# A rebuilt graph network kernel: transposed inputs from the host, scores from a centred vector, low halves on GpSimd

### Which function is being tuned?

```python
A = (adj != 0).astype(x.dtype)
h = x
for i in range(3):                                   # 16 graphs: h is 512 x 128
    m = jnp.einsum('bnd,de->bne', h, weight[i])
    aggr = jnp.einsum('bst,bsd->btd', A, m)
    gi = aggr @ w_ih.T + b_ih
    gh = h @ w_hh.T + b_hh
    r = sigmoid(i_r + h_r); z = sigmoid(i_z + h_z); n = tanh(i_n + r * h_n)
    h = (1.0 - z) * n + z * h
x = layernorm(x + h)
h = jnp.einsum('bnf,fo->bno', x, W)
s1 = h @ a1
s2 = h @ a2
e = leaky_relu(s1[:, :, None] + s2[:, None, :], negative_slope=0.2)
att = softmax(where(adj > 0, e, -9e15), axis=1)
x = layernorm(x + elu(jnp.einsum('bij,bjo->bio', att, h)))
```

### What was edited?

The kernel is rewritten around the same pipeline with the same lag of three graphs.

- The host hands over x and adj also transposed (xT, adjT), all weights transposed in one array and all vectors as columns. TensorE no longer turns x or the weights; adjT is a second load of 1 MB for each graph, and xT one of 256 KB.
- For the next aggregation TensorE turns the full fp32 state once (four transposes), and the halves are made from the turned state (high on ScalarE, low on VectorE), where before it turned both halves (eight transposes).
- s1 and s2 are dot products of the un-normalised sum y1 with a centred vector (W a minus its mean), times the inverse deviation: GpSimd multiplies (128x1024), VectorE sums over the rows and scales. One set of four transposes spreads s1 over the partitions. The x1 transposes, the s1 product, the s1 remainder and the score and mask matmuls on TensorE are gone.
- The mask (now from adjT, made on GpSimd) is added by VectorE as it reads the spread s1, with the minimum taken in the same instruction; ScalarE applies the leaky ReLU with s2 as bias (Prelu, in SBUF) and the exponential.
- The low halves of the state, of xT and of x are made on GpSimd, four subtractions of 128x512 for each graph that were VectorE's.
- The first normalisation moves from VectorE to ScalarE; some buffers of the GRU cell are PSUM banks, written in place; the attention's buffers are doubled.
- All iterations are unrolled with one order for each engine, with no loop and no orders of their own for the beginning and the end.

The order of each engine is new. TensorE, in iteration t: message z (t-1, layer 0), times_w (attention t-4), hidden n (t-2, layer 2), turn_h3 (t-3), aggregate and the gates of layer 2, spread_s1, aggregate and gates of layer 1, aggregate and gates of layer 0, turn_h (t-1, layer 1), attend (t-3).

```diff
 @block.gpsimd
+    def root(b, which):
+        g = attention(b)
+        pool.wait_ge(var_made[which], b + 1)
+        nc.gpsimd.tensor_tensor(g.var_eps[:, which, :], g.mv[:, which, :, 1], eps[:, :], ALU.add)\
+            .then_inc(eps_added[which], 1)
+        nc.gpsimd.tensor_tensor(g.minus_mean[:, which, :], g.mv[:, which, :, 0], minus_one[:, :], ALU.mult)\
+            .then_inc(mean_negated[which], 1)
+        pool.wait_ge(eps_added[which], b + 1)
+        nc.gpsimd.tensor_tensor(g.rstd[:, which, :], g.var_eps[:, which, :], minus_half[:, :], ALU.pow)\
+            .then_inc(rstd_made[which], 1)
+        pool.wait_ge(mean_negated[which], b + 1)
+        pool.wait_ge(rstd_made[which], b + 1)
+        nc.gpsimd.tensor_tensor(g.shift[:, which, :], g.minus_mean[:, which, :], g.rstd[:, which, :],
+                                ALU.mult).then_inc(shift_made[which], 1)
+    def products(b):
+        g = attention(b)
+        pool.wait_ge(y1_made, b + 1)
+        if b == 0:
+            pool.wait_ge(wa_mid_made, 2)
+        nc.gpsimd.tensor_tensor(
+            g.prod[:, :, :, :],
+            g.y1[:, :, :].rearrange("p (o s) d -> p o s d", o=1).broadcast_to([P, 2, NT, D]),
+            wa_mid[:, :, :].rearrange("p w (o d) -> p w o d", o=1).broadcast_to([P, 2, NT, D]),
+            ALU.mult).then_inc(prod_made, 1)
+    def make_off(b):
+        g = attention(b)
+        pool.wait_ge(adjT_loaded, 16 * (b + 1))
+        if b >= 2:
+            pool.wait_ge(masked, NT * (b - 1))
+        nc.gpsimd.tensor_scalar(g.off[:, :, :], adjT_in[:, :, :], 0.0, -BIG, ALU.is_le, ALU.mult)\
+            .then_inc(off_made, 1)
+    def low_x(g):
+        pool.wait_ge(x_hi_made, g + 1)
+        nc.gpsimd.tensor_tensor(as_nat(nat_lo[g % RING][:, :]), x_nat[:, :, :],
+                                as_nat(nat_hi[g % RING][:, :].bitcast(f32)), ALU.subtract)\
+            .then_inc(x_lo_made, 1)
+    def low_h(g, k):
+        pool.wait_ge(h_hi_made, SPLITS[g, k] + 1)
+        nc.gpsimd.tensor_tensor(hT_lo[g % RING][:, :], hT[g % RING][(k + 1) % 2][:, :],
+                                hT_hi[g % RING][:, :].bitcast(f32), ALU.subtract).then_inc(h_lo_made, 1)
...
 @block.tensor
-    def to_nat(t, k):
...
-        for part, src_T in ((0, hT_hi), (1, hT_lo)):
-            for s in range(NT):
-                last = nc.tensor.transpose(p_turn[:, part * N + s * P:part * N + (s + 1) * P],
-                                           src_T[:, k + 1, s * P:(s + 1) * P], ident_r[:, :])
-        last.then_inc(nat_turned, 1)
-    def turn_x(t):
...
-        for s in range(NT):
-            last = nc.tensor.transpose(p_xT[:, s * P:(s + 1) * P], x_nat[:, s, :], ident[:, :])
-        last.then_inc(xT_turned, 1)
-    def turn_x1(b):
...
-        for s in range(NT):
-            last = nc.tensor.transpose(g.gat[:, s * P:(s + 1) * P], g.x1[:, s, :], ident[:, :])
-        last.then_inc(x1T_turned, 1)
-    def s1_product(b):
...
-        split_product(g.gat[:, :], wa1_hi[:, :], wa1_lo[:, :], g.x1T_hi[:, :], g.x1T_lo[:, :], True, True)\
-            .then_inc(s1_done, 1)
-    def s1_remainder(b):
...
-        nc.tensor.matmul(g.gat[:, :], minus_eye_r[:, :], g.s1_parts[:, :], start=False, stop=True,
-                         skip_group_check=True).then_inc(s1_less_hi, 1)
-    def score(b, j):
...
-        dst = g.scores[j % 2]
-        nc.tensor.matmul(dst, two_rows_r[:, :], g.s1_parts[:, :], start=True, stop=False)
-        for s in range(NT):
-            last = nc.tensor.matmul(dst[:, s * P:(s + 1) * P],
-                                    off[:, b % RING, s, j * P:(j + 1) * P], mask_eye[:, :],
-                                    start=False, stop=(s == NT - 1))
-        last.then_inc(score_done, 1)
+    def turn(dst, src):
+        for s in range(NT):
+            last = nc.tensor.transpose(dst[:, s * P:(s + 1) * P], src[:, s * P:(s + 1) * P], ident[:, :])
+        return last
+    def spread_s1(b):
+        g = attention(b)
+        pe.wait_ge(s12_made, b + 1)
+        if b >= 1:
+            pe.wait_ge(yT_kept, b)
+        for s in range(NT):
+            last = nc.tensor.transpose(p_gat[:, s * P:(s + 1) * P],
+                                       g.s12[:, 0, s:s + 1].broadcast_to([P, P]), ident[:, :])
+        last.then_inc(s1_spread, 1)
...
 @block.scalar
-    def keep_nat(t, k):
-        act.wait_ge(nat_turned, turn(t, k) + 1)
-        nc.scalar.activation(h_nat[:, k + 1, :, :],
-                             p_turn[:, :].bitcast(f32).rearrange("p (h n) -> p h n", h=2), ACT.Identity)\
-            .then_inc(nat_kept, 1)
-    def keep_xT(t):
-        act.wait_ge(xT_lo_made, t + 1)
-        if not is_int(t) or t >= 1:
-            act.wait_ge(d_made, slot(t - 1, 0) + 1)
-        nc.scalar.activation(hT[:, 0, :], p_xT, ACT.Identity).then_inc(xT_kept, 1)
-    def relu_tile(b, j):
-        g = attention(b)
-        act.wait_ge(s2_made, b + 1)
-        act.wait_ge(score_done, NT * b + j + 1)
-        if j >= 2:
-            act.wait_ge(nege_made, NT * b + j - 1)
-        nc.scalar.activation(g.relu4[:, j % 2, :], g.scores[j % 2], ACT.Relu,
-                             bias=g.s2x4[:, j:j + 1], scale=4.0).then_inc(relu_done, 1)
+    def high_nat(g, k):
+        act.wait_ge(nat_turned, SPLITS[g, k] + 1)
+        nc.scalar.activation(nat_hi[g % RING][:, :], p_nat[:, :], ACT.Identity).then_inc(nat_hi_made, 1)
+    def normalize(b, which, dst, src):
+        g = attention(b)
+        act.wait_ge(rstd_made[which], b + 1)
+        act.wait_ge(shift_made[which], b + 1)
+        for s in range(NT):
+            last = nc.scalar.activation(dst[:, s, :], src[:, s, :], ACT.Identity,
+                                        bias=g.shift[:, which, s:s + 1], scale=g.rstd[:, which, s:s + 1])
+        return last
+    def leaky(b, j):
+        g = attention(b)
+        act.wait_ge(masked, NT * b + j + 1)
+        act.wait_ge(s12_made, b + 1)
+        nc.scalar.activation(g.prob[:, j, :], g.prob[:, j, :], ACT.Prelu, bias=g.s12[:, 1, j:j + 1],
+                             alpha=1.0 / ALPHA).then_inc(leaky_done, 1)
+    def exp_tile(b, j):
+        g = attention(b)
+        act.wait_ge(neg_max_made, b + 1)
+        act.wait_ge(leaky_done, NT * b + j + 1)
+        nc.scalar.activation(g.prob[:, j, :], g.prob[:, j, :], ACT.Exp, bias=g.neg_max[:, j:j + 1], scale=-ALPHA,
+                             accum_out=g.col_sum[:, j:j + 1]).then_inc(exp_done, 1)
...
 @block.vector
-    def split_h(t, k):
-        nc.vector.tensor_tensor(hT_lo[:, k + 1, :], hT[:, k + 1, :], hT_hi[:, k + 1, :].bitcast(f32),
-                                ALU.subtract).then_inc(h_lo_made, 1)
-    def make_off(b):
-        nc.vector.tensor_scalar(off[:, b % RING, :, :], adj_in[:, :, :], 0.0, None, ALU.is_le)\
-            .then_inc(off_made, 1)
-    def normalize(b):
-        g = attention(b)
-        for s in range(NT):
-            last = nc.vector.tensor_scalar(g.x1[:, s, :], g.y1[:, s, :], g.mv[:, 0, s, 0:1],
-                                           g.rstd[:, 0, s:s + 1], ALU.subtract, ALU.mult)
-        last.then_inc(x1_made, 1)
-    def split_x1T(b):
-        g = attention(b)
-        nc.vector.tensor_tensor(g.x1T_lo[:, :], g.gat[:, :], g.x1T_hi[:, :].bitcast(f32), ALU.subtract)\
-            .then_inc(x1T_lo_made, 1)
-    def make_s2(b):
-        g = attention(b)
-        for s in range(NT):
-            last = nc.vector.tensor_tensor_reduce(s2_junk[:, s, :], g.x1[:, s, :], wa2x4[:, :], 1.0, 0.0,
-                                                  ALU.mult, ALU.add, g.s2x4[:, s:s + 1])
-        last.then_inc(s2_made, 1)
-    def neg_e_tile(b, j):
-        g = attention(b)
-        nc.vector.tensor_tensor_reduce(g.neg_e[:, j % 2, :], g.scores[j % 2], g.relu4[:, j % 2, :],
-                                       -ALPHA, 3e38, ALU.add, ALU.min, g.neg_max[:, j:j + 1])\
-            .then_inc(nege_made, 1)
+    def make_t1(g, k):
+        dve.wait_ge(hn_kept, PLACE[g, k] + 1)
+        dve.wait_ge(r_tanh, PLACE[g, k] + 1)
+        nc.vector.scalar_tensor_tensor(t1[:, :], p_r[:, :], 1.0, hn[:, :], ALU.add, ALU.mult)\
+            .then_inc(t1_made, 1)
+    def make_h(g, k):
+        n = gate_bank(g, k)
+        dve.wait_ge(e_made, PLACE[g, k] + 1)
+        if k == 0 and g >= RING:
+            dve.wait_ge(h3_turned, g - RING + 1)
+        nc.vector.scalar_tensor_tensor(hT[g % RING][(k + 1) % 2][:, :], n[:, :], 0.5,
+                                       hT[g % RING][k % 2][:, :], ALU.mult, ALU.add).then_inc(h_made, 1)
+    def low_nat(g, k):
+        dve.wait_ge(nat_hi_made, SPLITS[g, k] + 1)
+        nc.vector.tensor_tensor(nat_lo[g % RING][:, :], p_nat[:, :], nat_hi[g % RING][:, :].bitcast(f32),
+                                ALU.subtract).then_inc(nat_lo_made, 1)
+    def sum_dots(b):
+        g = attention(b)
+        dve.wait_ge(prod_made, b + 1)
+        nc.vector.tensor_reduce(g.dots[:, :, :], g.prod[:, :, :, :], AX.X, ALU.add).then_inc(dots_made, 1)
+    def scale_dots(b):
+        g = attention(b)
```

(254 more changed lines are left out.)

1461 lines of the change are left out of this document (348 added, 1113 removed).

### What did one profiled run look like?

One profiled execution on the slowest core, in us unless ns is written; L12 is line 12 of the kernel. 1 busy time (PEld: TensorE's weight loads), 2 busy tenths in 40 slices (PEclk: granted clock), 3 DMA queues, 4 the chain that ended last, 5 costly groups with the idle time before them and its releaser, 6 DMA issues.

```text
span 509.1 us, 8612 instructions
## 1 busy us (share of the span) xinstructions
PE 472.5 (93%) x2357; PEld 355.1 (70%) x2357; DVE 432.8 (85%) x1169; ACT 389.7 (77%) x711; POOL 69.9 (14%) x108
## 2 busy tenths in 40 slices
PE   6699799999999999999999999999999999987681
PEld 4477687777778687777778787877777787745341
DVE  4577688989999998989999998989899999687744
ACT  3555478688788889798888889798888888776473
POOL 1000100003020210303020210303030200202012
PEclk9899899999999999999999999999999999999786
DMA  5230203030303113030403012030403010100001
GB/s 175 82 104 26 100 0 125 1 125 21 125 1 96 48 31 113 21 124 21 124 0 122 22 44 100 21 124 21 124 11 123 10 41 0 43 0 15 8 5 57
DMA packets 34639, 29.94 MB, mean 59 GB/s; under 512 B 1080, under 2 KB 26432, under 8 KB 34624
## 3 DMA queue, kind: packets, MB, share of 16 engines
q1 hardware_dynamic: 33680, 29.30, 17.9%
q10 hardware_dynamic: 944, 0.46, 0.3%
HBM read 25.56 MB, written 4.19 MB: 58 GB/s over the span
## 4 chain that ended last, share of the span: by engine, by line
PE 86%; DVE 5%; ACT 4%; DMA 2%; issue 2%; POOL 0%; SPq 0%; POOLq 0%; DVEq 0%
PE p_agg L436 17%; PE p_gat L573 10%; PE p_r L412 4%; PE p_z L412 4%; PE p_z L414 4%; PE p_z L413 4%; PE p_r L414 4%; PE p_r L413 4%; PE p_in L584 3%; PE p_turn L502 3%; PE p_hn L412 2%; PE p_in L412 2%; PE p_in L414 2%; PE p_in L413 2%; PE p_hn L413 2%; PE p_hn L414 2%
## 5 line engine op out<-in xcount | busy, mean ns | idle before, releaser
L436 PE MATMUL p_agg<-edge,h_nat 128*128 (+1 forms) x384 | 99.8, 402 | 0.0
L436 PEld LDWEIGHTS p_agg<-edge,h_nat 128*128 128x128 f32 x384 | 70.5, 190 | 15.2 <-ACT h_nat L877 0.4
L368 POOL TENSOR_TENSOR var_eps<-mv,eps 128x4 f32<-128x4 f32 x30 | 10.6, 353 | 423.2 <-DVE mv L1317 423.2
L573 PE MATMUL p_gat<-prob,x_div 128*128 128x512 f32 x120 | 55.0, 602 | 2.3 <-DVE x_div L1366 2.3
L838 ACT ACTIVATE agg_hi<-p_agg 128x512 fp32r<-128x512 f32 x48 | 28.8, 599 | 27.6 <-PE p_agg L436 26.5
L1222 DVE TENSOR_TENSOR agg_lo<-p_agg,agg_hi 128x512 fp32r<-128x512 f32 x48 | 33.2, 691 | 16.9 <-ACT agg_hi L838 15.9
L932 ACT ACTIVATE prob<-neg_e,neg_max 128x512 f32<-128x512 f32 x60 | 43.0, 720 | 0.8 <-DVE neg_max L1353 0.8
L868 ACT ACTIVATE nn<-t,cols 128x512 f32<-128x512 f32 x48 | 34.6, 722 | 11.5 <-DVE t L1239 11.2
L573 PEld LDWEIGHTS p_gat<-prob,x_div 128*128 128x128 f32 x120 | 22.9, 193 | 26.1 <-issue 22.1
L877 ACT ACTIVATE h_nat<-p_turn 128x1024 fp32r<-128x1024 f32 x32 | 32.9, 1027 | 10.0 <-PE p_turn L502 9.5
L852 ACT ACTIVATE tr<-p_r,half_b 128x512 f32<-128x512 f32 x48 | 33.0, 687 | 8.2 <-PE p_r L414 8.0
(11 more groups left out here) (201 smaller groups left out, 1233.0 us busy)
## 6 DMA issues: line engine op xcount, KB each, us to landing
adj_in<-in_adj SPq DMA_DIRECT2D x16, 1024.0 KB, 6.9
x_nat<-in_x SPq DMA_DIRECT2D x16, 256.0 KB, 2.7
x_res<-in_x SPq DMA_DIRECT2D x15, 256.0 KB, 7.2
out<-out_nat SPq DMA_DIRECT2D x15, 256.0 KB, 2.3
out<-hT SPq DMA_DIRECT2D x1, 256.0 KB, 2.6
w_nat<-in_L_gnn_weight ACTq DMA_DIRECT2D x1, 192.0 KB
whh_nat<-in_L_gnn_w_hh SPq DMA_DIRECT2D x1, 192.0 KB, 4.2
wih_nat<-in_L_gnn_w_ih ACTq DMA_DIRECT2D x1, 192.0 KB
```

Source lines behind the costliest of these rows:

```text
L436: last = nc.tensor.matmul(p_agg[:, :], h_nat[:, k, part, s * D:(s + 1) * D], edge[:, b % RING, s, :], start=(s == 0 and part == 1), stop=( ...
L573: last = nc.tensor.matmul(g.gat[:, :], g.x1_div[:, j, :], g.prob[:, j, :], start=(j == 0), stop=(j == NT - 1))
```

### How fast was the old version?

| what | before |
|---|---|
| time, median of 3 runs | 510.61 us (509.75 to 510.79) |
| span of the profiled execution | 509.1 us |
| PE busy | 472.5 us (93%), 2357 matmuls |
| VectorE busy | 432.8 us (85%) |
| ScalarE busy | 389.7 us (77%) |
| GpSimd busy | 69.9 us (14%) |
| HBM read, written | 25.56 MB, 4.19 MB (58 GB/s over the span) |
| chain of waits by engine | PE 86%, DVE 5%, ACT 4%, DMA 2%, issue 2% |

### What happened to the run time?

Slower: a run takes 16.9% more time than it did.

The changed kernel takes 597.31 us (median of 4 runs, 593.72 to 598.59) against 510.70 us before: 1.169 times as long, 95% interval 1.165 to 1.173. The forecast was 464 us; the outcome is slower, by 87 us.

The account below looks back on a forecast made before the run. TensorE was taken to bound the loop, its floor falling from 28.5 to 24.7 us. Sum: 510.6 - 48 (periods) - 8 (start) + 8 (end) + 4 (waits), about 466; stated as 464 us, range 440 to 486.

Parts of the forecast that it names:

- TensorE's floor: TensorE's busy time in each loop iteration: 28.5 us less 3.8, so 24.7 us.
- with TensorE still binding: In the loop, TensorE still sets the pace after the change, so about 13 periods save 3.7 us each, 48 us.
- the term of 4 us for all new waits: Waits caused by three engines near 23 us each may return some 4 us over the whole kernel.
- about 16 us in a period of 24.7: GpSimd's work in each iteration goes from 4.8 us to perhaps 16.
- The named other side: GpSimd's low halves, products and mask come late in h's chain: period 30.5 us, about 540 us; slower had 0.06.
- the price of a power of four elements: Sign of GpSimd's slowness: 1.15 us for a power of four elements, where VectorE needs 0.68 for 512.
- 3.3 us gained, where 8 were forecast: At the start, no turning of weights and fewer matmuls in the filling: together perhaps 8 us saved.
- 48 forecast over 13 periods: In the loop, about 13 periods save 3.7 us each, 48 us, with TensorE binding.
- 11.5 us more, where 8 were forecast: The end loses its own interleaved order, with two attentions side by side, and gives back perhaps 8 us.

### Why was the prediction wrong?

The forecast was 464 us, from a TensorE floor of 24.7 us for each graph and only 4 us in all for new waits. The kernel took 597.3 us.

- **The main cause.** The load of the transposed mask stood in the load queue behind the load of xT, which waits for the end of layer 2 of an older graph. It landed late, and released a conversion of 7.09 us on GpSimd, in front of the low half of the state that hidden n, TensorE's first piece for layer 2 in the next iteration, waits for. That closed a loop: 19.1 us from hidden n to the end of layer 2, 0.9 to the issue of the load, 5.2 until it has landed, 7.1 of conversion and 2.2 for the low half, together 34.5 us. TensorE stood 6.4 to 11.7 us in each of twelve iterations (96.5 us in all, with a short one at the start). Moving that one load ahead in its queue took the kernel from 597.3 to 493.2 us; leaving it late and giving the conversion to VectorE, at 1.22 us, took it to 491.1 us. So this loop needs both, the late load and the long instruction in an in-order queue that others depend on. Converting only half of the mask, with the load still late and the rest of the mask left out, gave back nearly half of the difference: 548.7 us.
- **The place of the conversion counts too.** With the load moved ahead but the conversion put last in GpSimd's order, the kernel took 575.1 us. The conversion then held up GpSimd's next piece, the shift for the output's normalisation, which ScalarE has ahead of the high half of the aggregate, and TensorE waited before the gates of layer 2 (55.1 us over the run).
- **TensorE's floor was right, or nearly.** The forecast took 4.1 us off the period of 28.5 us and put 0.35 us on, 24.7 us. With the load moved TensorE is busy for 25.03 us of a period of 26.19 us, at full clock.
- **The failed step** is "with TensorE still binding", and with it the term of 4 us for all new waits. TensorE did not bind: in a period of 34.36 us it was busy for 26.30, and the waits before hidden n alone were 96.5 us over the run. The forecast had GpSimd only as a sum, about 16 us in a period of 24.7. The sum was about right (17.4 to 18.4 us measured) and said nothing of waits. What had to be read from the changed kernel is when GpSimd's long piece could start and who stood behind it: the order of the load queue (xT, x_res, adjT) and its waits are in the code, and the forecast does not mention them. Nor does it price the conversion by itself.
- **The named other side** was the right engine with too small a price, and slower had a chance of only 0.06: GpSimd's low halves, products and mask late in the chain of h, a period of 30.5 us, 540 us. It did not name what made them late, the load. The period was 33.9 us on average over twelve, and the price of a power of four elements was no guide to it. The slower subtraction itself (1.28 us for 0.68) is not the cause: with the load moved it still ran on GpSimd, and the kernel took 493.2 us. With it back on VectorE and the load as late as before the kernel took 588.6 us, because the shift then stood behind the conversion.
- **Beginning and end.** From the start to the first attention product the kernel before takes 87.4 us, the one with the load moved 84.1: 3.3 us gained, where 8 were forecast. The twelve periods from that product on take 342.2 us before and 314.3 with the load moved: 27.9 us gained, for 48 forecast over 13 periods (2.3 us a period for 3.7, since about 1.2 us of each period is still waits). From the thirteenth product to the end it is 79.5 us before and 91.1 with the load moved: 11.5 us more, where 8 were forecast. That the single order for all iterations is what costs it was the forecast's reason, and no run isolates it. The sum of the three is -19.7 us, the difference of the two profiled spans (489.4 and 509.1 us). The changed kernel as it was has 94.3, 407.3 and 90.3 us: nearly all of its loss is in the twelve periods.
- **The clock.** TensorE's granted clock was 0.90 in an iteration of the changed kernel, against 1.00 before and 1.00 with the load moved. It was low behind the standstills: after one of 7.91 us it was 0.50, the 1.2 GHz level, for about 6 us, and then 1.00 again, and over the first 5 us or so behind five others it was 0.54 to 0.73; an aggregation's matmuls start 0.43 us apart in the slow stretch and 0.23 apart in the fast one. The slow stretch lies inside the loop: from hidden n to the end of layer 2 it is 19.1 us, and 17.5 with the load moved. This part of the loss follows from the waits and was gone with them.

### What carries over to other kernels?

When a load and a long conversion are added to an engine that others wait for, follow the in-order queues first: what does the load stand behind, when does the conversion start, and what stands behind the conversion. A share of 48% busy says nothing of that. Moving a consumer out of the way of the late long instruction here only showed the next consumer (587.4 and 588.6 us for 597.3); make the instruction start early, into a gap of its engine, or make it short.

### What did the runs show of the hardware?

GpSimd needs 7.09 us to compare and scale 128x2048 int32 to bf16, and 3.63 us for half; VectorE does the same instruction in 1.22 us. That is 5.8 times, while a subtraction of two 128x512 fp32 operands is 1.28 us against 0.68, 1.9 times. The Trainium skill, GPSIMD Engine Reference, section Engine selection, states about 2 times for two inputs, with which these traces agree, and that one-input work "is roughly line-rate"; for this instruction the measurement says otherwise, and it decides.

VectorE and GpSimd can shut each other out for a whole instruction. In one iteration of the changed kernel the edge conversion on VectorE began half a microsecond after GpSimd's; timeline of VectorE:

```profile
237.22 7.63 DVE L736 TENSOR_SCALAR edge<-adj_in 128x2048 fp32r<-128x2048 int32 x1
244.78 0.68 DVE L761 TENSOR_TENSOR p_in<-hT,p_in 128x512 f32<-128x512 f32 x1
```

GpSimd's conversion ran from 236.69 to 243.78, and the edge conversion, 1.20 us as a median, took 7.63 us, to 244.85. GpSimd's next subtraction, begun at 243.75, took 2.22 us for about 1.3. With the load moved ahead and the conversion last in GpSimd's order VectorE began first, by 0.12 us in the iteration looked at, and GpSimd's conversion took 8.07 us. The Trainium skill, SBUF — State Buffer, section SBUF: two separate sides, describes this as an exclusive lock of a shared port pair, which GpSimd and certain instructions of VectorE take and whoever starts first holds for its whole instruction; the stretched durations agree with it. The edge conversion was stretched like this once in the changed kernel, a small part of its time.
